# Two-sided softmax attention plus int8 FFN: heads with two score slots and one joined value product, layer-norm sums and transpose evacuations on ScalarE

### What is the reference?

```python
xn = layernorm(x)                                # x: (4, 2048, 2048) float32
w = (xn @ W.T) -> 16 heads of 128
q, k, v = rms_norm(w, g1), rms_norm(w, g2), rms_norm(w, g3)
att = einsum('bhid,bhjd->bhij', q, k) / sqrt(128)
score = softmax(att, axis=-1) + softmax(att, axis=-2)
s = einsum('bhij,bhjd->bihd', score, v) @ W
gate = silu((xn @ w_gate) * s_gate)              # int8 weights, 2048 x 8192
up = (xn @ w_up) * s_up
g = silu(((gate * up) @ w_down) * s_down)
out = x + s * g
```

### Which lines change?

In stage 1 the row sum of `x_t` moves from VectorE to a second pass on ScalarE, and the evacuation of the transposes moves from VectorE to ScalarE. In a head, the first eight score blocks use two PSUM slots of 1024 columns instead of four; each has its own row maximum instead of one for two; block 8 waits for the exponentials of blocks 6 and 7 instead of that of block 5. Both sets of scaled values are computed together, behind the column-sum arithmetic and the evacuation of `frow`; the two products with `Ei` become one interleaved sequence of 64 matmuls behind both sets. The head's transposes use banks 4 and 5 instead of 6 and 7. The unused `bnscr` goes.

```diff
-        A("V", lambda v, bi=bi: v.reduce_sum(lnst[:, 1:2], x_t[bi][:, :], axis=AX.X),
-          1, [("Yx", xload[bi])])
-        A("V", lambda v: v.tensor_scalar_mul(lnst[:, 2:3], lnst[:, 1:2], 1.0 / 2048.0), 1)
+        A("S", lambda s, bi=bi: s.activation(
+            xsq[:, :], x_t[bi][:, :], AF.Identity, bias=0.0, scale=1.0,
+            accum_out=lnst[:, 1:2]), 1, [("Yx", xload[bi]), ("V", last_xsq_V)])
+        ssum = M("S")
+        A("V", lambda v: v.tensor_scalar_mul(lnst[:, 2:3], lnst[:, 1:2], 1.0 / 2048.0),
+          1, [("S", ssum)])
...
-                    return v.tensor_copy(
+                    return v.copy(
                         xnT_lo[:, 4 * grp:4 * (grp + 1), 128 * tb:128 * (tb + 1)],
                         PS[:, bank * 512:(bank + 1) * 512])
...
-            A("V", vfn, 1, [("T", tg), ("T", xnTt_user[bj] if tb >= 8 else 0)])
+            A("S", vfn, 1, [("T", tg), ("T", xnTt_user[bj] if tb >= 8 else 0)])
...
             if rb < 8:
-                pofs = (rb % 4) * 1024
+                pofs = (rb % 2) * 1024
                 width = 1024
-                war = [("S", exp_done[rb - 4])] if rb >= 4 else []
+                war = [("S", exp_done[rb - 2] if rb >= 2 else 0)]
...
                 if rb == 8:
-                    war = [("S", exp_done[5])]
+                    war = [("S", exp_done[6]), ("S", exp_done[7])]
...
-            if rb < 8 and rb % 2 == 1:
-                base = ((rb - 1) % 4) * 1024
-                A("V", lambda v, rb=rb, base=base: v.reduce_max(
-                    nM[:, rb - 1:rb + 1],
-                    bass.AP(PS, base, [[4096, 128], [1024, 2], [1, 512]]),
-                    axis=AX.X, negate=True), 1, [("T", ta_marks[rb])])
...
+            A("V", lambda v, rb=rb, pofs=pofs: v.reduce_max(
+                nM[:, rb:rb + 1], PS[:, pofs:pofs + 512], axis=AX.X,
+                negate=True), 1, [("T", ta)])
...
-        A("V", vv2fn, 1, [("S", sem_marks)])
-        vvv2 = M("V")
...
-        A("T", y1fn, 1, [("V", vvv2), ("S", sexp_all)])
-        ty1 = M("T")
...
-        A("V", vv1fn, 1)
-        vvv1 = M("V")
...
         A("V", lambda v: v.tensor_copy(frow[:, :], PS[0:1, 2560:3584]), 1, [("T", tft)])
         vfrow = M("V")
+        def vvfn(v, h=h):
+            last = None
+            for rb in range(16):
+                src = rn[:, rb, 128 * h:128 * (h + 1)]
+                last = v.tensor_scalar_mul(vv1[:, rb, :], src, rS[:, rb:rb + 1])
+                last = v.tensor_scalar_mul(vv2[:, rb, :], src, eMf[:, rb:rb + 1])
+            return last
+        A("V", vvfn, 1, [("S", sem_marks)])
+        vvv = M("V")
...
-        def y2fn(t, h=h):
+        def yfn(t, h=h):
             last = None
             for rb in range(16):
                 for n in range(2):
-                    last = t.matmul(PS[:, 1024 + 512 * n:1024 + 512 * (n + 1)],
+                    last = t.matmul(PS[:, 512 + 512 * n:512 + 512 * (n + 1)],
+                                    vv2[:, rb, :], Ei[:, rb, 512 * n:512 * (n + 1)],
+                                    start=(rb == 0), stop=(rb == 15))
+                    last = t.matmul(PS[:, 1536 + 512 * n:1536 + 512 * (n + 1)],
                                     vv1[:, rb, :], Ei[:, rb, 512 * n:512 * (n + 1)],
                                     start=(rb == 0), stop=(rb == 15))
             return last
-        A("T", y2fn, 1, [("V", vvv1)])
-        ty2 = M("T")
...
+        A("T", yfn, 1, [("V", vvv), ("S", sexp_all)])
+        ty = M("T")
+        A("V", lambda v: v.tensor_tensor(scY1[:, :], PS[:, 512:1536], f_bc[:, :],
+                                         ALU.mult), 1, [("T", ty), ("V", vfbc)])
+        A("V", lambda v: v.tensor_tensor(scY2[:, :], scY1[:, :], PS[:, 1536:2560],
+                                         ALU.add), 1)
```

More of the change, by code:

```diff
@@ L142, in build @@
     sd_row = sb("sd_row", [1, 2048], F32, 184 * KB)
-    bnscr = sb("bnscr", [128, 24], F32, sml + 2688)
     C_EPSLN, C_EPSRMS, C_NHALF, C_I128, C_I2048, C_NEG1 = range(6)
@@ L245, in tfn @@
                 return last
-            A("T", tfn, 1, [("S", ln_xn_mark[bi]), ("V", trv_done[2 * (grp % 2)])])
+            A("T", tfn, 1, [("S", ln_xn_mark[bi]), ("S", trv_done[2 * (grp % 2)])])
             tg = M("T")
@@ L254, in vfn @@
                 def vfn(v, bj=bj, grp=grp, bank=bank):
-                    return v.tensor_copy(
+                    return v.copy(
                         xnT_t[bj][:, 4 * grp:4 * (grp + 1), :],
                         PS[:, bank * 512:(bank + 1) * 512])
-            A("V", vfn, 1, [("T", tg), ("T", xnTt_user[bj] if tb >= 8 else 0)])
-            trv_done[2 * (grp % 2)] = M("V")
+            A("S", vfn, 1, [("T", tg), ("T", xnTt_user[bj] if tb >= 8 else 0)])
+            trv_done[2 * (grp % 2)] = M("S")
         tr_done[bj] = M("T")
-        trv_all = M("V")
+        trv_all = M("S")
         for fh in range(2):
@@ L276, in wfn @@
                     return last
-                kw = [("V", trv_all), ("V", pw_user[slot])] if k == 0 else []
+                kw = [("S", trv_all), ("V", pw_user[slot])] if k == 0 else []
                 A("T", wfn, 1, kw + [whT_marks[k]])
@@ L319, in build @@
         for grp in range(4):
-            bank = 6 + (grp % 2)
+            bank = 4 + (grp % 2)
             def tfn(t, h=h, grp=grp, bank=bank):
@@ L339, in build @@
         exp_done = [0] * 16
-        ta_marks = [0] * 16
-        vm_last = 0
         for rb in range(16):
             if rb < 8:
-                pofs = (rb % 4) * 1024
+                pofs = (rb % 2) * 1024
                 width = 1024
-                war = [("S", exp_done[rb - 4])] if rb >= 4 else []
+                war = [("S", exp_done[rb - 2] if rb >= 2 else 0)]
             else:
@@ L365, in build @@
             A("T", afn, 1, [("V", vq)] + war)
-            ta_marks[rb] = M("T")
-            if rb < 8 and rb % 2 == 1:
-                base = ((rb - 1) % 4) * 1024
-                A("V", lambda v, rb=rb, base=base: v.reduce_max(
-                    nM[:, rb - 1:rb + 1],
-                    bass.AP(PS, base, [[4096, 128], [1024, 2], [1, 512]]),
-                    axis=AX.X, negate=True), 1, [("T", ta_marks[rb])])
[L373 to L388, removed]
+            ta = M("T")
+            A("V", lambda v, rb=rb, pofs=pofs: v.reduce_max(
+                nM[:, rb:rb + 1], PS[:, pofs:pofs + 512], axis=AX.X,
+                negate=True), 1, [("T", ta)])
+            vm = M("V")
+            A("S", lambda s, rb=rb, pofs=pofs: s.activation(
+                Ei[:, rb, :], PS[:, pofs:pofs + 1024], AF.Exp,
+                bias=nM[:, rb:rb + 1], scale=1.0,
+                accum_out=S1[:, rb:rb + 1]), 1, [("V", vm)])
+            if rb >= 8:
                 A("S", lambda s, rb=rb, pofs=pofs: s.activation(
@@ L392, in build @@
                     accum_out=S2[:, rb:rb + 1]), 1)
-                exp_done[rb] = M("S")
+            exp_done[rb] = M("S")
         sexp_all = M("S")
@@ L414, in csfn @@
                     last = t.matmul(
-                        PS[:, 3584 + jb:3584 + jb + 1],
+                        PS[:, jb:jb + 1],
                         Ei[:, rb, 128 * jb:128 * (jb + 1)],
@@ L419, in csfn @@
             return last
-        A("T", csfn, 1, [("S", sem_marks), ("V", vm_last)])
+        A("T", csfn, 1, [("S", sem_marks)])
         tcs = M("T")
[L422 to L429, removed]
-        A("T", y1fn, 1, [("V", vvv2), ("S", sexp_all)])
-        ty1 = M("T")
-        A("V", lambda v: v.tensor_copy(cs_sb[:, :], PS[:, 3584:3592]), 1, [("T", tcs)])
+        A("V", lambda v: v.tensor_copy(cs_sb[:, :], PS[:, 0:8]), 1, [("T", tcs)])
         A("V", lambda v: v.tensor_mul(cs_sb[:, :], cs_sb[:, :], eNg[:, 0:8]), 1)
```

### What did one profiled run look like?

The page is one execution under the profiler, slowest core; times in us unless marked ns, Lnnn a source line. Parts: engine busy times, 40 slices in busy tenths (PEclk is TensorE's granted clock), DMA queues, the critical chain, the costliest instruction groups (busy, mean ns, idle before and its releaser), DMA issues.

```text
span 3568.4 us, 29834 instructions; the slowest of 8 cores (3548.0 to 3568.4 us)
## 1 busy us (share of the span) xinstructions
PE 2578.2 (72%) x11176; PEld 1043.4 (29%) x11176; DVE 851.1 (24%) x1475; ACT 711.8 (20%) x1130; POOL 138.1 (4%) x221
## 2 busy tenths in 40 slices
PE   2555665666766766665889999876677999977565
PEld 0222222222222222221334444322223444432222
DVE  0333333333343443342112222101002222200101
ACT  0222224354345345333001111000001111100000
POOL 0000000000000000000000000011110000001010
PEclk9777776655665665665889999998998999999898
DMA  7110100000000000003334333354654433345553
GB/s 142 36 36 24 36 12 1 1 1 1 1 1 1 1 1 0 1 0 50 74 133 168 142 142 152 139 181 166 220 178 189 166 142 142 142 165 181 198 181 146
DMA packets 56304, 329.19 MB, mean 92 GB/s; under 512 B 4961, under 2 KB 4961, under 8 KB 43873
## 3 DMA queue, kind: packets, MB, share of 16 engines
q0 software_dynamic: 48384, 285.23, 22.8%
q1 hardware_dynamic: 7778, 42.05, 3.3%
HBM read 197.24 MB, written 12.58 MB: 59 GB/s over the span
## 4 chain that ended last, share of the span: by engine, by line
PE 49%; DMA 23%; DVE 11%; ACT 11%; issue 5%; DVEq 0%; ACTq 0%; POOLq 0%; POOL 0%; PEldq 0%; SPq 0%
DMA wdb<-wd_in 19%; PE PS L591 12%; PE PS L597 12%; PE PS L271 7%; PE PS L426 4%; PE PS L359 4%; PE PS L473 4%; ACT Ei L375 3%; PE PS L521 3%; ACT Ei L385 3%; ACT escr L389 3%; DMA whT<-wt_in 2%; DVE nM L381 1%; DVE rnT L333 1%; DVE vv L404 1%
## 5 line engine op out<-in xcount | busy, mean ns | idle before, releaser
L655 PE MATMUL PS<-wdb,fuse 128*128 128x512 bf16 x2048 | 532.9, 420 | 268.0 <-DMA wdb<-wd_in 243.9
L359 PE MATMUL PS<-rnT,rnTq 128*128 128x512 bf16 x768 | 360.5, 619 | 190.3 <-ACT escr L389 87.0
L591 PE MATMUL PS<-xnT_lo,wgb 128*128 128x512 bf16 x2048 | 466.5, 381 | 23.1 <-DVE outs_t L686 19.1
L597 PE MATMUL PS<-xnT_lo,wub 128*128 128x512 bf16 x2048 | 462.9, 379 | 0.0
L655 PEld LDWEIGHTS PS<-wdb,fuse 128*128 128x128 bf16 x2048 | 208.5, 106 | 592.4 <-issue 421.7
L591 PEld LDWEIGHTS PS<-xnT_lo,wgb 128*128 128x128 bf16 x2048 | 201.1, 98 | 269.0 <-issue 29.9
L597 PEld LDWEIGHTS PS<-xnT_lo,wub 128*128 128x128 bf16 x2048 | 200.4, 98 | 241.6
L615 DVE TENSOR_SCALAR guscr<-PS,suv 128x512 f32<-128x512 f32 x128 | 96.0, 750 | 696.2 <-ACT guscr L610 696.2
L375 ACT ACTIVATE Ei<-PS,nM 128x1024 bf16<-128x1024 f32 x128 | 142.6, 1114 | 541.2 <-DVE nM L369 530.6
L610 ACT ACTIVATE guscr<-PS,sgv 128x512 f32<-128x512 f32 x128 | 88.0, 687 | 796.2 <-PE PS L597 796.2
L359 PEld LDWEIGHTS PS<-rnT,rnTq 128*128 128x128 bf16 x768 | 80.5, 124 | 458.9 <-issue 458.9
(11 more groups left out here) (88 smaller groups left out, 1478.7 us busy)
## 6 DMA issues: line engine op xcount, KB each, us to landing
wdb<-wd_in POOLq DMA_DIRECT2D x128, 1024.0 KB, 5.3
wgb<-wg_in POOLq DMA_DIRECT2D x32, 2048.0 KB, 7.5
wub<-wu_in POOLq DMA_DIRECT2D x32, 2048.0 KB, 12.0
x_t<-x_in SPq DMA_DIRECT2D x16, 1024.0 KB, 5.8
whT<-wt_in POOLq DMA_DIRECT2D x8, 1024.0 KB, 14.9
xr_t<-x_in SPq DMA_DIRECT2D x8, 1024.0 KB, 6.6
out<-outs_t SPq DMA_DIRECT2D x8, 1024.0 KB, 4.4
ws_lo<-ws_in POOLq DMA_DIRECT2D x4, 1024.0 KB, 12.6
```

The source lines that it names most:

```text
L359: last = t.matmul(PS[:, pofs + 512 * n: pofs + 512 * (n + 1)], rnTq[:, 128 * rb:128 * (rb + 1)], rnT[:, 512 * n:512 * (n + 1)], start=True ...
L591: last = t.matmul(PS[:, pg:pg + 512], wgb[wbi][:, k, 128 * ib:128 * (ib + 1)], xnT_lo[:, k, 512 * sp:512 * (sp + 1)], start=(k == 0), stop ...
L597: last = t.matmul(PS[:, pu:pu + 512], wub[wbi][:, k, 128 * ib:128 * (ib + 1)], xnT_lo[:, k, 512 * sp:512 * (sp + 1)], start=(k == 0), stop ...
L655: last = t.matmul(PS[:, pofs + 512 * n:pofs + 512 * (n + 1)], fuse[:, ic, 256 * tp + 128 * tb2:256 * tp + 128 * (tb2 + 1)], wdb[wbi][:, u, ...
```

### How fast was the old version?

| what | value |
|---|---|
| time, median of 2 runs | 3568.17 us (3563.27 to 3573.08) |
| profiled execution, its own time | 3569.91 us |
| its span (core 1, the slowest; cores from 3548.0) | 3568.4 us |
| PE busy | 2578.2 us, 72% |
| VectorE (DVE) busy | 851.1 us, 24% |
| ScalarE (ACT) busy | 711.8 us, 20% |
| chain that ended last, by engine | PE 49%, DMA 23%, DVE 11%, ACT 11%, issue 5% |
| first and last transpose of the heads (L325) | 572.2 and 1598.8 us |
| 750 to 950 us, inside the heads | PE busy 135.21, DVE 77.96, ACT 84.81 us of 200; granted clock 0.63 |
| 250 to 450 us, inside stage 1 | PE busy 108.75, DVE 69.54, ACT 53.47 us of 200; granted clock 0.75 |

### What was expected?

It took a serial chain, not an engine, to bound the time where the change acts. Its terms, 16 x (3.5 + 5.2) + 8 = 147 us, gave 3715 us, 8 times in 10 between 3675 and 3745.

### What happened to the run time?

The kernel now needs 4.5% more time.

The changed kernel takes 1.0451 times as long as the kernel before (95% interval 1.0407 to 1.0494). Its profiled execution took 3721.2 us against 3569.91 us.

The account below looks back on a forecast made before the run.

Parts of the forecast that it names:

- Score slots: Head, score blocks: two slots take about 3.4 us per round of two blocks; block 8's exponential comes 3.5 us later per head.
- Tail: End of each head: column sums, arithmetic, frow and both scalings precede the products in series; net 5.2 us more per head.
- later start: End of each head: the products start 8.9 us later, behind column sums, arithmetic, frow and both scalings.
- vanished pause: End of each head: the 2.6 us pause between the two products vanishes, a gain.
- faster matmuls: End of each head: 64 matmuls in one run pay the slow clock's start once, about 16.2 us, 2.4 less.
- exposed evacuation: End of each head: the second evacuation comes behind the last matmul, 1.3 us more.
- The term of the heads: All 16 heads: 16 x (3.5 + 5.2) us more, from score blocks and the end of each head.
- the stage 1 term: Stage 1: two ScalarE passes end about 0.5 us later than the removed VectorE sum, evacuations cost the same; 8 us over 16 blocks.
- The way to not slower: Heads: 64 unbroken matmuls hold a raised clock through the next scores; 8 us less per head, about 3590 us; within 2%: 0.04.

### Why was the prediction right, and which terms were off?

The prediction was 3715 us, that is 147 us more than before; the profiled execution took 3721.2 us for 3569.91 us, 151 us more.

**The main cause.** The kernel became slower because in each of its 16 heads, a serial chain, work that had run under other work was put in front of it. The larger part is the tail of the head: there the first value product now waits for the column arithmetic, for `frow` and for both scalings on VectorE, so that TensorE starts it 12.0 us after the column sums begin instead of 2.8 us. With the tail alone put back, the heads were 94.1 us shorter than in the changed kernel (1070.3 for 1164.4 us). The smaller part is the score blocks: with the score part alone put back the heads were 48.7 us shorter, and the kernel took 3673.63 for 3721.2 us.

**Score slots: right.** The prediction said that a round of matmuls, maximum and exponential in one of two PSUM slots takes about 3.4 us for two blocks, and that block 8's matmuls, computed ahead before, become exposed: its exponential 3.5 us later. The trace after shows a round of 3.37 us, and 17.69 us from the first score matmul to that exponential where it was 14.15 us, so 3.54 us. What comes after block 8 is the same length in both kernels, 21.78 us. The doubled number of maxima is no part of the loss: with four slots and single maxima the stretch up to block 8's exponential took 12.7 us on average, with four slots and paired maxima 14.2 us, since the first exponential need not wait for a second block. The kernel took 3628.92 us for 3673.63 us; 25 of these 45 us are that stretch.

**Tail: the mechanism right, the size nearly so.** The prediction summed 8.9 us of later start, 2.6 us of vanished pause and 2.4 us of faster matmuls in return, and 1.3 us of exposed evacuation, net 5.2 us. (The pieces that it names for the start come to 11.3 us, and less the 2.8 us of the kernel before that is 8.5 us; 0.4 us of the 8.9 are not accounted for in its text.) Over all heads the trace shows 9.2 us of later start, 16.2 us instead of 21.2 us from the first to the last product, so 5.0 us in return as predicted, and 1.3 us behind the last matmul: the tail grew by 5.5 us on average. From one head to another it is between 4.6 and 6.2 us, by how many of the products run before the granted clock rises: after the change the products run at the lower clock for 2.9 us in some heads and for 5.9 us in others.

**Two errors that partly cancel.** The prediction had 16 x 8.7 = 139 us in the heads and 8 us in stage 1; measured are 148 us in the heads and 3 us ahead of them on the slowest core. The term of the heads was 9 us too small: 0.3 us per head in the tail, and the rest in small pieces of each head, in score parts and transposes that are about 0.1 us longer each. That the total came out within 4 us is owed in part to the stage 1 term, which was too large.

**Which half of the tail counts.** With only the scalings moved ahead of `frow`, and the vv2 scaling under the column sums, the kernel took 3680.82 us, 40 us less than the changed kernel. With only the joined product split into two sequences it took 3692.95 us, 28 us less: 21 us since one evacuation (1.2 us and its hand-off) runs under the second product, the rest with a shorter start at the lower clock. What is left of the tail's loss was not run by itself. The argument for it is that the first product needs neither the column arithmetic nor `frow` nor the vv1 scaling, and still stood behind all three when the scalings came early: it started 10.0 us after the column sums began, 2.8 us in the kernel before.

**Stage 1: a term too large.** The prediction charged 8 us, 0.5 us in each of 16 blocks, for the second ScalarE pass, taking the evacuation on ScalarE to cost the same 0.7 us as on VectorE. The pass does delay the normalisation by about what it said, 0.47 us in a usual block (5.91 to 6.38 us from the first pass). But the evacuation of 128 x 512 takes 0.586 us on ScalarE against 0.691 us on VectorE, which gives 0.28 us back over the four of a block. A block is then 0.19 us longer (12.13 to 12.32 us up to the first projection matmul), 3 us over 16 blocks. With stage 1 alone changed the kernel took 0.999 times as long as before.

**The way to not slower did not happen.** It was that 64 matmuls without a break would bring the clock up and hold it through the next head's scores. The first half came true: the products start at the lower level of 1.2 GHz, behind 4.4 us in which TensorE did nothing, and reach 2.4 GHz after 2.9 to 5.9 us. The second did not: in the head that starts at 1118.40 us the granted clock is 0.50, the lower level, already in the transposes that follow the joined run after a pause of 3.7 us (in a head of the kernel before it was 0.77 there, after a pause of 2.4 us), and it is 0.50 to 0.51 through the first score part of all 16 heads. The Trainium skill, "TensorE: Matmul & The Clock Gate", section "Wait — 56ns, not 53.3ns?", gives 426.7 ns from start to start of 512-column matmuls at the low level and 215.7 ns at the high one; the trace agrees, with 0.43 us (1098.60 to 1099.03) and then 0.216 us (ten from 1103.93 to 1106.09). The mean clock over the whole run is lower after, 0.799 for 0.813. It does not make the loss: the matmuls of the heads' scores were busy 354.7 us after and 360.5 us before, and TensorE as a whole 10 us less.

### What carries over to other kernels?

In a serial chain of stages, ask of each operation what the next stage needs from it. Only that belongs ahead; the rest belongs under the longest run of matmuls. Here one long matmul sequence gave 5.0 us per head and the later start that it needed cost 9.2 us. A cut in PSUM slots shows its price at two places: the round of one slot (matmul + maximum + exponential + hand-offs) divided by the slots against the slowest engine's pace (1.7 against 1.3 us here), and the first block behind it that had been computed ahead. A pass moved from one engine to another is to be priced with all that moves along: here the second pass cost 0.47 us per block and the faster evacuations gave 0.28 us back, which the whole time did not show. A single stretch of a trace can be an unusual one: the same stretch in several blocks or heads says what is usual.

### What did the runs show of the hardware that was not expected?

- With four slots and single maxima, TensorE ran ten score matmuls in one piece (3.97 us) at the head's start and its granted clock over the first score part was 0.77, not 0.50; it was 0.76 to 0.77 in 15 of the 16 heads. The pairs of matmuls that follow took 0.59 us instead of 1.01:

```profile
1082.28 3.97 PE L359 MATMUL PS<-rnT,rnTq 128*128 128x512 bf16 x10 [1.87 <-DVE rnTq L339]
1086.96 0.59 PE L359 MATMUL PS<-rnT,rnTq 128*128 128x512 bf16 x2 [0.71 <-ACT Ei L371]
```

  ScalarE set the pace there (1.30 us for each exponential), so the shorter matmuls themselves gain little. In the tail of this head the products ran at the lower level for 3.3 us (1129.98 to 1133.25); over the 16 heads it was 2.9 to 4.6 us, 3.3 us on average, against 2.9 to 5.9 us, 4.6 us on average, in the changed kernel. Why the clock rose earlier was not tried; over the whole run the mean granted clock was 0.821 against 0.799, and the time was 14 us less than the forecast from the waits alone.
- The ScalarE evacuation of a 128 x 512 block from PSUM to bf16 took 0.586 us and the VectorE one 0.691 us.
